# A second PSUM bank for the down product of a quantised feed-forward

**Profiler page.** One profiled execution on the slowest core, in us unless ns is written; L12 is line 12 of the kernel. 1 busy time (PEld: TensorE's weight loads), 2 busy tenths in 40 slices (PEclk: granted clock), 3 DMA queues, 4 the chain that ended last, 5 costly groups with the idle time before them and its releaser, 6 DMA issues. The chain is left out here.

```text
span 2970.4 us, 62543 instructions; the slowest of 8 cores (2890.0 to 2970.4 us)
## 1 busy us (share of the span) xinstructions
PE 1998.9 (67%) x22744; PEld 1289.3 (43%) x22744; DVE 2469.8 (83%) x2431; ACT 2238.8 (75%) x2859; POOL 2202.7 (74%) x1734
## 2 busy tenths in 40 slices
PE   1256677886998666666666666665667766677776
PEld 0123344443444355555555555553334433344443
DVE  7786689855888678888888888887999999889994
ACT  6986667642555489889988998887888888788882
POOL 6776678772567567876677667717999999898893
PEclk9987799999999767676667666667899899888888
DMA  6755668886333561000000010015211000522222
GB/s 205 233 181 194 210 215 296 260 250 214 140 144 138 173 161 29 25 26 24 35 20 21 20 39 20 20 36 129 84 32 35 27 27 25 112 70 71 79 81 93
DMA packets 175679, 311.39 MB, mean 105 GB/s; under 512 B 34741, under 2 KB 98698, under 8 KB 173450
## 3 DMA queue, kind: packets, MB, share of 16 engines
q1 hardware_dynamic: 175370, 307.28, 33.5%
HBM read 216.66 MB, written 90.58 MB: 103 GB/s over the span
## 5 line engine op out<-in xcount | busy, mean ns | idle before, releaser
L1854 DVE TENSOR_TENSOR_SCAN s_hb<-s_ab,h_sb,s_psu 128x896 f32<-128x896 f32 (+1 forms) x512 | 820.8, 1663 | 75.4 <-PE s_psu L1633 65.4
L1895 POOL TENSOR_TENSOR s_hcb<-s_hb,s_Crep 128x896 bf16<-128x896 f32 (+1 forms) x512 | 766.3, 1528 | 111.1 <-DVE s_hb L1854 99.0
L1385 DVE SCALAR_TENSOR_TENSOR pf_E<-pf_E,pf_psu 128x1344 f32<-128x1344 f32 x482 | 732.7, 1552 | 130.6 <-ACT pf_E L1294 85.8
L1294 ACT ACTIVATE pf_E<-pf_D,A_sb 128x1344 f32<-128x1344 f32 x482 | 661.2, 1425 | 71.3 <-DVE pf_E L1385 68.7
L1206 PE MATMUL pf_psu<-pf_Bd,pf_dxT 128*128 128x64 bf16 x10080 | 522.6, 223 | 281.4 <-DVE pf_E L1385 277.7
L1206 PEld LDWEIGHTS pf_psu<-pf_Bd,pf_dxT 128*128 128x128 bf16 x10080 | 470.8, 117 | 347.8 <-issue 345.5
L1816 ACT ACTIVATE s_ab<-s_dt,A_sb 128x896 f32<-128x896 f32 (+1 forms) x512 | 439.3, 871 | 36.4 <-DVE s_hb L1854 34.7
L1633 PE MATMUL s_psu<-s_Bd,s_dxT 128*128 128x64 bf16 x5632 | 275.5, 202 | 194.8 <-DVE s_hb L1854 177.1
L1633 PEld LDWEIGHTS s_psu<-s_Bd,s_dxT 128*128 128x128 bf16 x5632 | 235.8, 104 | 337.1 <-issue 316.5
L490 DVE SCALAR_TENSOR_TENSOR w_x<-w_big,w_x 128x1024 f32<-128x1024 f32 (+1 forms) x224 | 258.9, 1156 | 35.3 <-ACT w_big L723 31.1
L1643 PE MATMUL s_psy<-s_hcb,eye_sb 128*128 128x512 bf16 (+1 forms) x768 | 263.3, 408 | 29.6 <-POOL s_hcb L1895 28.2
(11 more groups left out here) (159 smaller groups left out, 3804.6 us busy)
## 6 DMA issues: line engine op xcount, KB each, us to landing
w_xl<-x_pre SPq DMA_DIRECT2D x42, 512.0 KB, 4.3
sxc<-c_xc SPq DMA_DIRECT2D x48, 448.0 KB, 2.8
pf_xct<-sxc SPq DMA_DIRECT2D x15, 1344.0 KB, 6.1
racc<-f_r SPq DMA_DIRECT2D x33, 512.0 KB, 5.8
w_x<-wg SPq DMA_DIRECT2D x22, 512.0 KB, 6.6
w_xl<-x_own SPq DMA_DIRECT2D x22, 512.0 KB, 4.6
w_x<-wu SPq DMA_DIRECT2D x22, 512.0 KB, 6.6
f_r<-racc SPq DMA_DIRECT2D x22, 512.0 KB, 7.7
```

What stands on the lines that cost most here:

```text
L1294: act.activation(out=Eb[k % 4][:], in_=Db[et % 2][:, t0:t0 + CW], func=AF.Exp, scale=A_sb[:, col:col + 1])._wait_ge(b_cs.sem, et + 1).then ...
L1385: v.scalar_tensor_tensor(Eb[k % 4][:], Eb[k % 4][:], 1.0, ps_u[k % 2][:, 0:CW], ALU.mult, ALU.mult, accum_out=acc[:, col, c:c + 1])._wait_ ...
L1854: v.tensor_tensor_scan(hb[k % 4][:, 0:width(w)], ab[k % 4][:, 0:width(w)], ps_u[k % 2][:, 0:width(w)], h0_sb[:, col:col + 1], ALU.mult, AL ...
L1895: pool.tensor_tensor(hcb[k % 4][:, 0:wd], hb[k % 4][:, 0:wd], Crep[:, n, 0:wd], ALU.mult)._wait_ge(s_h.sem, k + 1).then_inc(s_hc.up())
```

**Old kernel.**

| what | us |
|---|---|
| median of 3 runs (lowest to highest) | 3048.09 (2976.53 to 3067.24) |
| profiled execution, its own time | 2971.95 |
| its span on the slowest core (core 3) | 2970.4 |
| spans of the odd cores | 2966.3 to 2970.4 |
| spans of the even cores | 2890.0 to 2895.5 |
| core 3, VectorE busy from 400 to 500 us, from 500 to 600 us, from 600 to 700 us | 95.27, 83.10, 53.83 |
| core 3, TensorE busy in the same stretches | 79.75, 80.99, 81.64 |
| down products on core 3, first to last start | 202.4 to 703.0 |
| first matmul of the projection behind them | 714.92 |

**Reference program.**

```python
def fp4_linear(x, w):
    xq = fp4_quant_dequant(x)      # per block of 16: scale = max|x|/6, nearest grid value
    wq = fp4_quant_dequant(w)
    return jnp.einsum('bsk,nk->bsn', xq, wq)
gate = fp4_linear(x, w_gate)       # 1024 -> 2816
y = fp4_linear(x, w_up)
h = jax.nn.silu(gate) * y
return fp4_linear(h, w_down)       # 2816 -> 1024
```

**Patch.** For units of parts 2 and 3 (`u >= NO`) the second half of the down product (`h == 1`) is written to `ps_z`, seen as 512 floats, and added from there. The first of these waits until all turned tokens have been evicted. From then on a half waits for the addition of the half two before it, where it waited for the one directly before it.

```diff
+        ps_zd = ps_z[:].rearrange("p a b -> p (a b)").bitcast(F32)
+        down_bank = lambda u, h: ps_zd if u >= NO and h == 1 else ps_d[:]
...
-                    v.tensor_tensor(r, ps_d[:], r, ALU.add)._wait_ge(f_dn.sem, 2 * u + h + 1).then_inc(f_s.up())
+                    v.tensor_tensor(r, down_bank(u, h), r, ALU.add)._wait_ge(f_dn.sem, 2 * u + h + 1).then_inc(f_s.up())
...
                 def down(pe, u, h):
                     nb = PARTS[u // NO][1]
                     pe.wait_ge(w_ev.sem, at[u] + 1)
-                    if 2 * u + h >= 1:
+                    if u == NO and h == 1:
+                        pe.wait_ge(n_te.sem, NT)
+                    elif u > NO:
+                        pe.wait_ge(f_s.sem, 2 * u + h - 1)
+                    elif 2 * u + h >= 1:
                         pe.wait_ge(f_s.sem, 2 * u + h)
                     for b in range(nb):
-                        mi = pe.matmul(ps_d[:], hqT[u % 3][:, b, :], dn_w[u // NO][:, b, h * CH:(h + 1) * CH],
+                        mi = pe.matmul(down_bank(u, h), hqT[u % 3][:, b, :], dn_w[u // NO][:, b, h * CH:(h + 1) * CH],
                                        start=(b == 0), stop=(b == nb - 1))
                     mi.then_inc(f_dn.up())
```

More of the change, by code:

```diff
@@ L244, in quantise_and_feed @@
         big = ps("w_big", [128, D])
+        ps_zd = ps_z[:].rearrange("p a b -> p (a b)").bitcast(F32)
+        down_bank = lambda u, h: ps_zd if u >= NO and h == 1 else ps_d[:]
+        if turns[-1] + 2 > at[NO]:
+            raise ValueError("a tile is turned after the turning bank is given to the down products")
         w_ld = [Sem(nc, f"w_ld{j}") for j in range(NB)]
```

**Effect.** About level: a run takes 0.47% less time than it did.

| what | before | after |
|---|---|---|
| median of all six runs, us | 3012.31 (2971.14 to 3067.24) | 2960.16 (2956.6 to 3041.68) |
| ratio, after to before | | 0.9953, 95% interval 0.9935 to 0.9971 |
| spans of the odd cores in the profiled execution, us | 2966.3 to 2970.4 | 2958.0 to 2960.7 |
| spans of the even cores, us | 2890.0 to 2895.5 | 2866.5 to 2876.5 |
| core 3, start of the last addition of a down product, us | 703.37 | 692.63 |

The kernel is 0.5% faster, about 14 us, with 9 to 19 us inside the interval. The two medians hold different numbers of disturbed runs; the ratio is taken without them, and it is the figure to read.

A forecast was written before the change was run, and what follows sets the result against it. VectorE was taken to pace the rounds until only down products remain at the end of part 3; there 6 us, plus some 2 us just before, make 8 us: 3048 - 8 = 3040 us, range 2960 to 3065.

The forecast's parts named there:

- The middle of part 3: Rounds with gate and up products: TensorE's wait moves from the first half's addition to VectorE's product; round stays 10.69 us.
- Part 2: On the cores that end last, nothing much gained: VectorE, busy 95 of 100 us from 400 to 500, paces rounds.
- The pure tail: End of part 3, gate and up products over: about seven halves at 0.9 us each give 6 us.
- The rounds just before it: Rounds of part 3 just before the stretch where only halves and additions alternate: some 2 us gained.
- The 8 us reach the end: The projection begins when the last down product is done, so the whole 8 us gain shortens the kernel.
- The time, 3040 us: Whole kernel: 3048 us before less 8 us gives 3040 us, 0.3% less, range 2960 to 3065.
- within 2%: Whole kernel: time changes by no more than 2% either way, chance 0.90.
- The bound: Window from 610 to 706 us: TensorE's waits for additions, 14.0 us over 18 times, are about the most gained.

**Why the prediction was right in its mechanism and short in its sum.**

The main cause: at the end of part 3 of the feed-forward, where an odd core has only down products left for its last eight units, TensorE and VectorE no longer take turns on one bank. On core 3 those sixteen additions went from 39.96 to 27.68 us, 12.28 us less, and the first matmul of the projection behind them came 10.36 us earlier, at 704.56 instead of 714.92 us. With the second bank in the last eight units alone the kernel took 0.9966 of the time before (0.9955 to 0.9978); with it everywhere but there it took 0.9995 (0.9978 to 1.0013).

- *The middle of part 3 gives nothing, because VectorE's chain of addition, two roundings, second addition and product sets the round.* Right. The round stayed at 10.69 us; the 0.48 us wait for the addition went and the wait for the product grew from 0.42 to 0.88 us.
- *Part 2 gives nothing on the cores that end last, because VectorE is busy 95 of the 100 us from 400 to 500 and paces the rounds.* Right that nothing is gained, but it cost something, which the prediction did not reckon with. From 410 to 662 us TensorE's wait for the additions fell from 13.0 to 1.0 us, and its other waits grew by 11.1, that for ScalarE to empty the gate bank alone from 27.8 to 34.4. Behind one of these waits, grown from 1.62 to 2.96 us, TensorE's granted clock was 0.50 (the lower of its two levels, 1.2 of 2.4 GHz) for 5.9 us, and the stretch from the first addition of part 2 to the last eight units went from 257.33 to 258.38 us.
- *The pure tail gives seven halves at 0.9 us, 6 us.* Right: with only the last four units on two banks the end stretch shortened by 6.5 us.
- *The rounds just before it give some 2 us.* This is the step that failed. They give 5.85 us: 0.2, 1.95, 1.94 and 1.7 us in the four rounds. The prediction gave no row for this term; 2 us over four rounds is about one wait of 0.5 us in each. But the trace had two waits in each, 0.48 us ahead of the second half and up to 1.41 us ahead of the next unit's first half. The larger one comes from order and not from the addition's length: the addition of the second half stands behind two roundings of together 2.15 us in VectorE's program, and with one bank the next unit's down product waited for all of that. With two banks TensorE runs ahead through the roundings, and a round falls from 5.62 us to 3.68, the length of VectorE's own work.
- *The 8 us reach the end.* What the drain gains does, and it is 12.28 us on core 3. At the first matmul of the projection 10.36 of them are left: 1.05 were lost in part 2, 0.49 because part 2 had begun that much later in this execution, and 0.38 because the projection came 11.93 us behind the start of the last addition where it came 11.55. At the end of the core's span 10.2 are left. With 5.85 for the rounds and 6.43 for the pure tail, less 1.05, the sum is 11.2 us or 0.4%, where 8 us or 0.3% was forecast. The measured ratio of 0.9953 is 14 us with 9 to 19 us in its interval, so 11.2 lies inside it; where the other 3 us come from, if they are there, is open.
- *The time, 3040 us.* It hung on a median of 3048.09 us that was itself drawn from runs 3% apart, so only the difference said something. The measured median of 2960.16 us is 80 us below the forecast and 0.16 us inside its range of 2960 to 3065, which is luck; the call of "within 2%" holds by the ratio.
- *The bound, that the window from 610 to 706 us can give no more than its 14.0 us of waits for additions.* It held: on core 3 the stretch shortened by 12.28 us. Here it was a better guide to the size than the sum of parts.

The Trainium skill, page "Perfetto Trace Analysis", section "Matmuls", says that independent groups of matmuls should go round through different PSUM banks, so that emptying one overlaps the next group. This case's traces agree where nothing else paces TensorE (2.55 us a half to 1.51) and show its limit where something does (10.69 us a round with one bank and with two).

**What to carry to other kernels.**

A second buffer removes a wait, but it shortens a stretch only where the engine that was released has nothing else to wait for: follow the engine to its next wait for the same partner before counting the gain, and look at the drain of a pipeline by itself, where the other products have ended. Where the removed wait only makes another longer, look at the granted clock behind the longer one: here the stretch ahead of the drain lost 1.05 us. In a drain, count every wait in a round, and look at what stands ahead of the releasing instruction in its engine's program; the sum of one wait over the window, here 14.0 us, was a quick upper bound for the 12.28 us gained.

**What the runs showed besides.**

The even cores gained more than the odd ones, 19 to 24 us by their spans in the two profiled executions, core by core, and it did not count. On core 2 it was 574.88 us from the first addition to the one at 768.90 us, and it is 568.43 to the same one at 762.00, so part 2 and the rounds up to that point gave 6.4 us there; the last eight units went from 39.95 to 27.56 us. With the second bank everywhere but in the last eight units, the even cores' spans were 2878.0 to 2886.1 us against 2890.0 to 2895.5 before, while the kernel's time stayed: the same change, in the same program, pays in part 2 on one kind of core and not on the other. The trace shows one difference: on core 2 VectorE waited 0.62 us for the down product ahead of the addition at 530.35 us, and a round of part 2 took 10.56 us; after the change it waits 0.16 us at 528.94 and the round takes 10.09. On the odd cores VectorE had no such wait there from 406 to 560 us. Whether that is all was not tried.

With the drain faster, the load of the running sum begins to show in it: on the odd cores VectorE waited up to 2.49 us for it in the kernel with two banks in the last eight units, and up to 1.00 us in the kernel with two banks everywhere, where before it had waited in those units for nothing but the products.
